# Two unread bf16 matmuls between the first chunks of each pair's main product, with a new order in places

## The diff under test

In each of the pairs 0 to 6, TensorE does two more matmuls, after chunk 0 and after chunk 1 of the main product: `fill` multiplies the bf16 rows `lrow` and `rrow` (128 x 512) into `ba[:, 1, :]`, where nothing reads it and `state_y(n, 1)` writes next. From pair 1 on it waits until ScalarE has read the output of the pair before out of that bank. VectorE does `x_decayed` ahead of `cb` in every pair. In the last pair, TensorE does the sums of squares of pair 6 ahead of `totals`, ScalarE does all its exponentials for G ahead of the second output sum of pair 6, and TensorE gets ten 128x128 f32 products (`keep_busy`) with the identity that nobody reads.

```diff
@@ VectorE, step(n, p, k)
                 turn(n)
+                x_decayed(n)
                 cb(n)
-                x_decayed(n)
                 dct2(m)
@@ VectorE, last pair
             turn(PAIRS - 1)
+            x_decayed(PAIRS - 1)
             cb(PAIRS - 1)
-            x_decayed(PAIRS - 1)
             y_norm(PAIRS - 2, 0)
@@ ScalarE, last pair
             out_sum(PAIRS - 2, 0)
-            main(PAIRS - 1, range(2, 6))
+            main(PAIRS - 1, range(2, 8))
             out_sum(PAIRS - 2, 1)
-            main(PAIRS - 1, range(6, 8))
             y_square(PAIRS - 1, 0)
@@ TensorE
+            def keep_busy(times):
+
+                for _ in range(times):
+                    mm(bb[:, 0, 0:P], C["ident"], C["ident"], start=True, stop=True)
+
+            def fill(n):
+
+                if later(n):
+                    pe.wait_ge(o_ready, 2 * n)
+                mm(ba[:, 1, :], lrow[:, 0, :], rrow[:, 0, 0:4, :].rearrange("p k i -> p (k i)"), start=True, stop=True)
@@ TensorE, step(n, p)
                 diff(n, 3)
-                main(n, range(0, 2))
+                main(n, range(0, 1))
+                fill(n)
+                main(n, range(1, 2))
+                fill(n)
                 state_y(n, 1)
@@ TensorE, last pair
             turn(PAIRS - 1)
-            totals(PAIRS - 1)
             y_squares(PAIRS - 2, 0)
             y_squares(PAIRS - 2, 1)
+            totals(PAIRS - 1)
             cb(PAIRS - 1, 0)
...
             main_late(PAIRS - 1, 1)
             out_gates1(PAIRS - 2)
+            keep_busy(6)
             y_squares(PAIRS - 1, 1)
             out_gates2(PAIRS - 2)
+            keep_busy(4)
             out_product(PAIRS - 1, 1, 0)
```

## What the kernel has to compute

```python
x = x + dct2d(_gn(x))                  # einsum with Wx, then with Wy
x = x + _L1_conv_ref(_gn(x), ...)

# _L1_conv_ref, per image, u: (L = 1024, 64)
zxbcdt = u @ in_proj_w.T               # z0, x0, z (64 each), xBC (128), dt (4 heads)
dt = softplus(dt + dt_bias)
xconv = silu(causal_conv4(xBC) + conv_b)          # -> xs (64), B (32), C (32)
def step(hstate, inp):                            # A = -exp(A_log)
    hstate = hstate * exp(dt * A) + dt * x[..., None] * B
    return hstate, einsum('bhpn,bn->bhp', hstate, C)
y = scan(step) + D * xs
y = y * silu(z)
y = y * rsqrt(mean(y * y) + EPS) * norm_w
out = concat([silu(z0) * x0, y]) @ out_proj_w.T
s = sigmoid(relu(out.mean((2, 3)) @ se_w1.T + se_b1) @ se_w2.T + se_b2)
return out * s
```

## Baseline

| | us |
|---|---|
| median of 3 runs | 368.59 (367.83 to 370.8) |
| the profiled execution, its own time | 369.41 |
| its span in the profile | 367.6 |
| PE busy | 329.5 (90%) |
| DVE busy | 258.0 (70%) |
| ACT busy | 200.5 (55%) |
| POOL busy | 94.1 (26%) |

### Its profile

One profiled execution on the slowest core, in us unless ns is written; L12 is line 12 of the kernel. 1 busy time (PEld: TensorE's weight loads), 2 busy tenths in 40 slices (PEclk: granted clock), 3 DMA queues, 4 the chain that ended last, 5 costly groups with the idle time before them and its releaser, 6 DMA issues. The chain is left out here.

```text
span 367.6 us, 11448 instructions
## 1 busy us (share of the span) xinstructions
PE 329.5 (90%) x5008; PEld 190.9 (52%) x5008; DVE 258.0 (70%) x506; ACT 200.5 (55%) x329; POOL 94.1 (26%) x99
## 2 busy tenths in 40 slices
PE   2549989999999999999999999999999999979872
PEld 1124656456644656447554656465755755455530
DVE  3645577858956887667977888868797797645534
ACT  1014844667545954558555854676556845674331
POOL 2400036103520136003340136003520344020500
PEclk9858999999989997899999999999999999995966
DMA  8855121510260205402261105411250225020202
GB/s 278 183 122 136 36 65 29 148 29 13 61 173 17 62 24 119 115 14 85 61 140 50 54 33 119 114 33 65 62 118 14 84 61 117 16 85 2 61 0 114
DMA packets 21265, 28.58 MB, mean 78 GB/s; under 512 B 15328, under 2 KB 15328, under 8 KB 21216
## 3 DMA queue, kind: packets, MB, share of 16 engines
q1 hardware_dynamic: 21216, 27.86, 29.1%
HBM read 8.19 MB, written 4.19 MB: 34 GB/s over the span
## 5 line engine op out<-in xcount | busy, mean ns | idle before, releaser
L1080 PE MATMUL ba<-gmat,xdt 64*32 64x64 f32 x2048 | 42.3, 224 | 3.1 <-POOL gmat L362 0.7
L1080 PEld LDWEIGHTS ba<-gmat,xdt 64*32 64x32 f32 x2048 | 32.5, 109 | 23.8 <-issue 21.7
L348 POOL TENSOR_TENSOR xdt<-xbt,g_dt 128x256 f32<-128x256 f32 x32 | 22.1, 718 | 71.7 <-DVE xd L556 71.7
L334 POOL TENSOR_TENSOR gs<-gs,mhalf 128x1 f32<-128x1 f32 x16 | 8.8, 550 | 116.7 <-DVE gs L407 116.7
L959 PE MATMUL fa<-uu,conv_w 128*128 128x512 f32 x64 | 34.1, 614 | 0.0
L960 PE MATMUL fa<-uu,conv_w 128*128 128x512 f32 x64 | 32.6, 591 | 0.0
L769 ACT ACTIVATE xbc<-fa,wgt 128x512 f32<-128x512 f32 x32 | 21.8, 682 | 15.7 <-PE fa L960 15.6
L362 POOL TENSOR_TENSOR gmat<-gmat,cbs 128x512 f32<-128x512 f32 x16 | 20.3, 1269 | 34.0 <-ACT gmat L795 34.0
L734 ACT ACTIVATE u<-x,gs 128x1024 f32<-128x1024 f32 x8 | 9.9, 1241 | 33.2 <-DVE gs L412 33.2
L339 POOL TENSOR_TENSOR x<-x_in,x 128x1024 f32<-128x1024 f32 x7 | 16.5, 2360 | 33.1 <-DVE x L468 33.1
L607 DVE TENSOR_TENSOR ystack<-yg,ba 64x512 f32<-64x512 f32 x32 | 21.4, 669 | 3.2 <-ACT ba L814 2.7
(11 more groups left out here) (144 smaller groups left out, 728.3 us busy)
## 6 DMA issues: line engine op xcount, KB each, us to landing
uu<-u SPq DMA_DIRECT2D x32, 256.0 KB, 4.4
x_in<-in_x SPq DMA_DIRECT2D x8, 512.0 KB, 5.3
ystack<-mlp SPq DMA_DIRECT2D x16, 256.0 KB, 3.5
out<-res SPq DMA_DIRECT2D x8, 512.0 KB, 2.9
rrow<-in_rrows SPq DMA_DIRECT2D x4, 512.0 KB, 8.8
ct<-xbc SPq DMA_DIRECT2D x16, 128.0 KB, 2.3
wgt<-in_weight SPq DMA_DIRECT2D x1, 803.5 KB, 6.5
cst<-in_const SPq DMA_DIRECT2D x1, 520.0 KB, 4.6
```

Of the source, the lines that this page charges most:

```text
L348: nc.gpsimd.tensor_tensor(xdt[:, b, :, :, at:at + HDIM], turned_x(b)[:, :, odd::2, :], per_head(g_dt[:, :], b)[:, :, odd::2, :], ALU.mult)\
L1080: last = mm(ba[r:r + 2 * HDIM, s, j * SUB:(j + 1) * SUB], xdt[steps, b, i, pair, odd * 2 * HDIM:(odd + 1) * 2 * HDIM], gmat[i][steps, b, 2 ...
```

## A guess before measuring

TensorE was taken to bound the middle pairs, waiting on other engines at a lowered clock only in the last. Terms: 3.2 - 2.0 - 2.2 - 2.5 - 1.4 - 1.0 - 1.0 = -6.9 us, so about 361.5 us, range 356.5 to 367.0.

## On the chip

Faster: a run takes 2.9% less time than it did.

The changed kernel takes 358.31 us (median of 4 executions, 356.96 to 365.41) against 368.21 us (367.72 to 370.8) for the kernel before on the same chip: ratio 0.9705, 95% interval 0.9633 to 0.9778, so faster by 3.0%. Executions of one kernel differ here by how many stretches at half the TensorE clock they meet; the ratios leave the most disturbed ones out, while medians are over all executions. The profiled execution took 356.96 us, with a span of 355.2 us and a mean granted clock of 0.976 (before: 369.41, 367.6, 0.936).

The account below looks back on a forecast made before the run.

Parts of the forecast that it names:

- The last pair: Last pair: x scaled ahead of the C B copy closes a 2.25 us hole (-2.2 us) and part of the half-clock stretch (-2.5 us).
- ScalarE's order in the last pair: Last pair: two exponentials no longer held behind a late output sum, so TensorE waits less for G products, -1.4 us.
- The identity products: Last pair: ten products fill holes such as 1.98 us ahead of the second sum of squares, keeping full clock, -1.0 us.
- The price of the fills and the middle waits: Pairs 0 to 6: fills cost +3.2 us, 0.5 of it waiting; state product no longer waits in middle pairs, -2.0 us.
- What the fills give: Middle pair with 6 us at clock 0.51: fills raise TensorE's activity, one-in-three chance of saving about 3 us, -1.0 us.
- The rival: Fills cost 3.2 us and more, last pair stays low-clocked, two more middle half-clock stretches: about 373 us; chance of slower 0.05.

## Looking back

### Why the prediction was right

The forecast was 361.5 us, from -6.9 us in all (368.59 less 6.9 is 361.7, said as about 361.5), in a range of 356.5 to 367.0 us; measured were 358.3 us, 9.9 us below the kernel before. Direction and range held. The gain was larger than forecast, mainly through one term that was put too small, what the two unread bf16 matmuls per pair (the fills) give. Part of the size is luck: how many half-clock stretches an execution meets varies. The changed kernel's own four took 356.96 to 365.41 us, and eleven executions of the kernel before on another chip 364.63 to 373.15 us.

**The main cause** of the gain is TensorE's clock. A middle pair at full clock did not get shorter (39.6 to 39.8 us before, 39.8 us after), timed from one pair's totals product to the next; what went are stretches at half clock in the middle pairs and in the last pair, and the waits of the last pair. In the profiled executions 4.8 us came from five middle pairs (203.7 to 198.9 us) and 8.2 us from the last pair and the end (46.4 to 38.2 us); outside of these two stretches the changed kernel took 0.6 us more, which gives the 12.4 us between the spans (367.6 and 355.2 us).

**The last pair: right.** The forecast was that VectorE's scaling of x ahead of its copy of C B would close a hole of 2.25 us and, with it, part of the half-clock stretch behind it, 4.7 us together. With this order alone put back in the last pair, the hole and a granted clock of 0.57 to 0.58 over 12 us came back, and the part from the last transposes to the end took 5.4 us more; 3.1 us of that are beyond the wait itself. The wait had cost more through the clock than by its own length. Closing it is needed but not enough: the new VectorE order alone, put into the kernel before, closed the hole and shortened the stretch from the last transposes to the first G product by 4.1 us (20.4 to 16.4 us), and yet the clock fell there to 0.73 over six microseconds. The changed kernel took 14.8 us; what else of the change held its clock was not taken apart.

**ScalarE's order in the last pair: right.** Forecast -1.4 us; with the output sum again ahead of the last two exponentials TensorE waited 0.28 and 0.70 us for the last G products, and the same part took 1.1 us more.

**The identity products: right.** Forecast -1.0 us; without them TensorE idled 1.98 us, the second sum of squares took 2.08 us in place of 1.12, and the part took 1.1 us more. Each put back alone, the three add up to 7.6 of the 8.2 us. The sums of squares ahead of the totals on TensorE, the fourth change in the last pair, were in neither the forecast nor a run of their own.

**The price of the fills and the middle waits: near.** The fills were put at +3.2 us and the closed wait for x at -2.0 us. The fills alone made a full-clock pair 0.4 to 0.6 us longer (40.2 us against 39.6 to 39.8), which is 2.8 to 4.2 us over seven pairs. The new VectorE order alone made it some 0.2 us shorter (39.4 to 39.5 us), about 1.5 us over seven. With both, a pair took 39.8 us, against 39.3 to 39.6 us with the order and no fills. Together they left the pair as long as it was, where +1.2 us had been forecast for all.

**What the fills give: under-sized.** The forecast counted -1.0 us, a chance of one in three of saving about 3 us, since one stretch at a clock of 0.51 had been looked at. There were two such pairs in the profile before (41.61 and 42.96 us), 5.2 us above their undisturbed neighbours, and both were gone. Six executions each on one chip had a median of 357.32 us with the fills and 362.46 us without; of all ten executions with them, nine took 359.71 us or less, of ten without them three did. So by the medians the fills pay for themselves and give about 5 us more. By the ratios to the kernel before the difference is smaller and not certain: 0.9643 (0.9596 to 0.9691) and 0.9710 (0.9642 to 0.9778), whose intervals overlap. The traces side with the medians: five profiled executions with fills and the new VectorE order had 0, 0, 0, 2 and 3 half-clock stretches ahead of the last pair, each of 3.4 us, and four with that order and without fills 3, 3, 4 and 4, more than half of them of 6.8 us. What rules out that a longer pair is all it takes is the run in which work of the same length was put ahead of the wide transposes of each pair instead: 363.77 us, ratio 0.9817 (0.9766 to 0.9868), with clocks of 0.78, 0.58 and 0.72 in three windows of six microseconds. Its pairs at full clock were as long as with the fills (39.7 to 39.8 us), and all six of its executions were slower than all six with the fills.

**The rival: half seen.** The case for slower had the fills cost their time while stretches at half clock come anyway. That is what the fills did in the kernel before, without the rest of the change: 370.50 us against a median of 370.61, and by the ratio 1% slower (1.0105, 1.0035 to 1.0176), with one middle pair of 43.32 us. The new VectorE order alone, without fills, gave 366.04 us, and three of its middle pairs met such stretches. Neither part showed in the middle what both together did. Nor are the two a guarantee: the profiles of two kernels with the same middle code (one with VectorE's old order back in the last pair, one with ScalarE's) had two middle pairs each of 41.1 to 41.2 us, and the former a third stretch just ahead of the last pair.

In every window read the clock can be made up of the two levels 0.5 and 1.0 (1.2 and 2.4 GHz). The Trainium skill, "TensorE: Matmul & The Clock Gate", section "What's actually happening", says that a gate passes half of the pulses or all of them by how busy the engine has lately been; the traces agree on the two levels, with 2.07 us at 0.5 and 1.12 us at 1.0 for the same two matmuls. The section "A second HAM failure mode: psum-queue depth-cycling" of that page of the Trainium skill tells of a kernel whose small idle times between groups of matmuls make the clock swing; here the waits of 0.3 to 0.4 us in a pair and the hole of 2.25 us fit that, but with the fills and the new order most middle pairs kept the clock while the wait for the output sum stayed (0.4 us in a pair before and after), so idle time is not all of it.

Open is what in the fills does it, and whether their place or their kind counts. They are 128 rows high and 512 columns wide, and stand between products of 32 and 64 rows. A fill of fewer rows, or an f32 product at this place, was not tried, and the work that was moved was f32 and 128 columns wide, so that its kind differed as well as its place. Nor was it tried how the fills do with the old VectorE order in the middle and the rest of the change in the last pair.

### What to carry to other kernels

Where TensorE is the bound, a wait of it can cost its length and a half-clock stretch behind it (here 5.4 us for a hole of 2.25 us, but only 1.1 us for waits of 0.28 and 0.70 us): read the granted clock of the windows behind each hole before writing the hole off, and close the hole by the order on the engine that feeds it. Two unread full-array matmuls, which made a pair 0.4 to 0.6 us longer when added alone, can pay for themselves if they stand in the thin stretch of small products ahead of the fall; here they did so only together with the closed wait for x, and other unread work of the same length at another place brought nothing. Such a gain shows in how many executions meet a half-clock stretch, so look at the clock and time of every execution, and count half-clock pairs over the whole trace, not at one place.

### What the runs showed of the hardware that was not expected

A TensorE stretch that the profile calls fully busy can fall to half clock: in the changed kernel without its fills six microseconds were 5.65 us busy with 227 matmuls, most of them small, at a clock of 0.89, and the next six fully busy at 0.54 with 49 matmuls. Here are these windows:

```profile
96.00:102.00 6.00, 5.65 (x227) 4.50 (x215) 4.48 (x12) 3.13 (x6) 3.15 (x4) 0.89 0.37 91
102.00:108.00 6.00, 6.00 (x49) 2.49 (x46) 3.38 (x11) 2.88 (x5) 2.25 (x2) 0.54 0.97 238
```

The same code met such stretches in some pairs and executions and not in others: in that trace the pairs that began at 81.45, 163.39 and 245.47 us took 42.6 to 42.7 us, and those between 39.3 and 39.5 us.

The record of the granted clock can lack the start of a trace. The changed kernel's two profiles have a mean granted clock of 0.976 and 0.994 and the same span of 355.2 us. In the second the clock reads 1.00 from the start, but the two matmuls that take 1.13 us at full clock take 2.08 us there:

```profile
26.90 2.08 PE L949 MATMUL fa<-u,wgt 128*128 128x512 f32 x2
```

So mean clocks of two traces are compared only from where both have the record, or by the time of one and the same matmul.
